# A decoder layer on one core: score shift on VectorE with one 616-column exponential, low parts of the shared network moved, loads and products reordered

**Profiler page.** One profiled execution on the slowest core, in us unless ns is written; L12 is line 12 of the kernel. 1 busy time (PEld: TensorE's weight loads), 2 busy tenths in 40 slices (PEclk: granted clock), 3 DMA queues, 4 the chain that ended last, 5 costly groups with the idle time before them and its releaser, 6 DMA issues.

```text
span 497.5 us, 8299 instructions
## 1 busy us (share of the span) xinstructions
PE 398.5 (80%) x2616; PEld 353.0 (71%) x2616; DVE 315.0 (63%) x705; ACT 211.8 (43%) x554; POOL 177.6 (36%) x160
## 2 busy tenths in 40 slices
PE   4898568788786778768577397895599999999776
PEld 3686457667676677757466296885599999998666
DVE  2758747775668666876874878366265555675652
ACT  2462334465464564366445225062144444433130
POOL 2364522235211622243321558445720005323720
PEclk9899869989999999999877688787799999999997
DMA  8910559220101010010600016101734446635321
GB/s 212 312 25 10 103 139 346 58 26 4 23 0 17 9 18 8 5 21 7 177 1 1 0 36 208 53 24 44 231 105 137 141 149 192 213 107 178 97 86 42
DMA packets 63105, 44.34 MB, mean 89 GB/s; under 512 B 30067, under 2 KB 59875, under 8 KB 63075
## 3 DMA queue, kind: packets, MB, share of 16 engines
q1 hardware_dynamic: 60003, 35.55, 25.9%
q0 software_dynamic: 3072, 8.39, 5.3%
HBM read 22.48 MB, written 20.19 MB: 86 GB/s over the span
## 4 chain that ended last, share of the span: by engine, by line
PE 53%; DVE 18%; ACT 9%; issue 8%; POOL 8%; DMA 3%; SPq 1%; DVEq 0%; POOLq 0%; ACTq 0%
PE psS L292 5%; PE psS L294 5%; PE psS L293 5%; ACT c_exp L652 4%; PE psO L292 4%; PE psO L294 3%; PE psO L293 3%; POOL c_prob L481 3%; PE psM L292 3%; PE psE L1555 3%; PE psM L294 3%; PE psM L293 2%; PE psE L292 2%; PE psE L293 2%; PE psE L294 2%
## 5 line engine op out<-in xcount | busy, mean ns | idle before, releaser
L481 POOL TENSOR_TENSOR c_prob<-c_exp,c_inv 128x616 f32<-128x616 f32 x32 | 43.0, 1371 | 130.8 <-DVE c_inv L1187 70.4
L652 ACT ACTIVATE c_exp<-psS,c_neg_max 128x77 f32<-128x77 f32 x256 | 57.6, 372 | 16.4 <-DVE c_neg_max L1180 15.3
L537 POOL DMA_INDIRECT y_back<-ys_dram,slot_i x32 | 31.5, 983 | 80.4 <-DMA ys_dram<-y_rows 63.9
L1555 PE MATMUL psE<-ident,c_prob 128*128 128x128 f32 x160 | 30.1, 308 | 30.2 <-DVE c_probT_lo L886 18.3
L886 DVE TENSOR_TENSOR c_probT_lo<-psE,c_probT_hi 128x512 fp32r<-128x512 f32 (+1 forms) x48 | 29.7, 619 | 30.5 <-ACT c_probT_hi L581 30.5
L1555 PEld LDWEIGHTS psE<-ident,c_prob 128*128 128x128 f32 x160 | 20.0, 154 | 37.2 <-DVE c_probT_lo L886 29.6
L581 ACT ACTIVATE c_probT_hi<-psE 128x512 fp32r<-128x512 f32 (+1 forms) x48 | 26.0, 542 | 41.1 <-PE psE L1555 41.1
L526 POOL DMA_INDIRECT xs_dram<-xn,slot_i x32 | 32.7, 1023 | 11.7 <-issue 8.3
L1541 PE MATMUL psS<-mask_add,ident_b 128*128 128x308 bf16 x64 | 21.5, 336 | 15.0 <-ACT c_exp L652 10.2
L1185 DVE TENSOR_REDUCE c_sum<-c_exp 128x8 f32<-128x616 f32 x32 | 25.2, 788 | 12.4 <-ACT c_exp L652 12.4
L886 DVE TENSOR_TENSOR hT_lo<-psS,hT_hi 128x512 fp32r<-128x512 f32 x24 | 16.6, 691 | 25.5 <-ACT hT_hi L581 25.5
(11 more groups left out here) (258 smaller groups left out, 1364.5 us busy)
## 6 DMA issues: line engine op xcount, KB each, us to landing
xs_dram<-xn SPq DMA_DIRECT2D x2, 3072.0 KB, 15.9
xs_rows<-xs_dram SPq DMA_DIRECT2D x24, 256.0 KB, 3.5
ys_dram<-y_rows SPq DMA_DIRECT2D x24, 256.0 KB, 2.3
e_w_lo<-in_L_ffn_ew SPq DMA_DIRECT2D x16, 256.0 KB, 4.7
x<-in_x SPq DMA_DIRECT2D x1, 1536.0 KB, 8.3
s_raw<-in_L_ffn_sw SPq DMA_DIRECT2D x3, 512.0 KB, 9.2
out_x<-x SPq DMA_DIRECT2D x3, 512.0 KB, 3.6
vb<-v_dram SPq DMA_DIRECT2D x64, 20.0 KB, 2.1
```

The lines of the kernel that those rows point to most:

```text
L481: g.tensor_tensor(c_prob[:, f, 0:KEYS, :].rearrange("p k h -> p h k"), c_exp[:, f, :, :], rep(c_inv[:, f, :], 2, [P, HT, KEYS]), ALU.mult) ...
L537: g.indirect_dma_start(out=y_back[:, t % ROWS_BACK, k, :], out_offset=None, in_=ys_dram[h], in_offset=bass.IndirectOffsetOnAxis(ap=slot_i[ ...
L652: last = a.activation(c_exp[:, f, h, :], psS[:, 2 * f + h // HB, (h % HB) * KEYS:(h % HB) * KEYS + KEYS], ACT.Exp, bias=c_neg_max[:, f, h: ...
L1555: last = t_.transpose(psE[:, (g - 4 * n) * P:(g - 4 * n + 1) * P], c_prob[:, f, c * KROWS:(c + 1) * KROWS, :].rearrange("p k h -> p (k h)" ...
```

**Old kernel.**

- profiled execution: 499.29 us, span 497.5 us
- TensorE matmul busy: 398.5 us (80%)
- VectorE busy: 315.0 us (63%)
- ScalarE busy: 211.8 us (43%)
- GpSimd busy: 177.6 us (36%)
- mean granted TensorE clock: 0.911 of full speed
- chain that ended last, by engine: PE 53%, DVE 18%, ACT 9%, issue 8%, POOL 8%, DMA 3%

**Task.**

```python
x = x + causal_softmax((n(x) @ Wq) @ (n(x) @ Wk).T / 16) @ (n(x) @ Wv)
# cross attention: 16 heads of 16, 77 context keys, biases, an output projection
x = x + softmax(qh @ kh.T / 4, masked) @ vh ... @ cWo.T + cbo
# feed forward: a shared gated network and 8 experts, 2 for each token
xf = n(x)
shared = (silu(xf @ sw1) * (xf @ sw3)) @ sw2            # 256 -> 512 -> 256
routed = sum over the token's 2 experts of gate * (gelu(xf @ ew1[e]) @ ew2[e])
x = x + shared + routed
```

**Change tried.** Four things are changed.

1. Cross-attention scores: VectorE, behind the maximum, adds the negated maximum to the scores in two instructions of 308 columns, from PSUM into c_exp. ScalarE then makes one exponential of 616 columns in place, in SBUF. TensorE's next scores wait for the subtraction and no longer for the exponential.
2. The low parts of the shared network's hidden layer for chunks 0 and 1 move from GpSimd to VectorE (act32 and hT as before); GpSimd sends the rows without them between.
3. The loads of sorted rows wait for the fourth hidden product of chunk 0 (and for the scattered rows), and no longer for the shared output of chunk 1. TensorE's waits ahead of the expert steps are moved behind the first transposes.
4. TensorE makes the first hidden product of the next chunk ahead of the shared output of the one before, for chunks 0 to 1 and 2 to 3; the combining of returned rows on VectorE is spread over the last two chunks.

```diff
@@ sync
-            sp.wait_ge(y_done, 4)
+            sp.wait_ge(sh_done, FT)
             for j in range(ROWS_IN + 2):
                 load_block(j)
@@ gpsimd
-            def shared_lo(c, u):
-                pool.wait_ge(sh_hi, nth(FT, c, u))
-                g.tensor_tensor(hT.lo[:, u, :], act32[:, u % 2, 1, :], f32(hT.hi[:, u, :]), ALU.subtract).then_inc(sh_lo, 1)
...
             send_rows(0)
-            shared_lo(0, 0)
             send_rows(1)
-            shared_lo(0, 1)
             rstd_of(OWN_STATS + 3)
...
+            for t in range(2, NT):
                 send_rows(t)
@@ scalar
             def exps(p, t, f):
-                n = 2 * t + f
-                act.wait_ge(xs_max, nth(8, p, n))
-                if t > 0 or not first_pair(p):
-                    act.wait_ge(xs_norm, nth(8, p, n - 2))
-                for h in range(HT):
-                    last = a.activation(c_exp[:, f, h, :], psS[:, 2 * f + h // HB, (h % HB) * KEYS:(h % HB) * KEYS + KEYS],
-                                        ACT.Exp, bias=c_neg_max[:, f, h:h + 1])
-                last.then_inc(xs_exp, 1)
+                act.wait_ge(xs_sub, nth(8, p, 2 * t + f))
+                a.activation(c_exp[:, f, :, :], c_exp[:, f, :, :], ACT.Exp).then_inc(xs_exp, 1)
@@ vector, shift
                 d.reduce_max(c_neg_max[:, f, :].rearrange("p (j h) -> p j h", j=2), s, AX, negate=True).then_inc(xs_max, 1)
+                if t > 0 or not first_pair(p):
+                    dve.wait_ge(xs_norm, nth(8, p, n - 2))
+                else:
+                    dve.wait_ge(v_lo_c, B // 2)
+                dve.wait_ge(xs_max, nth(8, p, n))
+                for j in range(2):
+                    h = slice(HB * j, HB * j + HB)
+                    last = d.tensor_tensor(c_exp[:, f, h, :], s[:, j, :, :],
+                                           rep(c_neg_max[:, f, h], 2, [P, HB, KEYS]), ALU.add)
+                last.then_inc(xs_sub, 1)
@@ vector, shared network of chunks 0 and 1
             shared_mul(0, 0)
             norm_stats(OWN_STATS + 3, 3)
+            shared_lo(0, 0)
             shared_mul(0, 1)
             block_experts(0)
+            shared_lo(0, 1)
...
@@ vector, shared network of chunks 2 and 3
             shared_mul(2, 2)
+            combine(HNT)
             shared_lo(2, 2)
             shared_mul(2, 3)
+            combine(HNT + 1)
             shared_lo(2, 3)
-            for t in range(HNT, HNT + TP):
-                combine(t)
+            shared_mul(3, 0)
+            combine(HNT + 2)
+            combine(HNT + 3)
             add_shared(2)
...
@@ tensor, scores
-                    pe.wait_ge(xs_exp, nth(8, p, 2 * t + f - 2))
+                    pe.wait_ge(xs_sub, nth(8, p, 2 * t + f - 2))
@@ tensor, feed forward
             router(2)
+            shared_hidden(1, 0)
             shared_out(0)
...
-            pe.wait_ge(sh_mul, 2 * FT)
-            pe.wait_ge(y_added, 4)
-            pe.wait_ge(ew1_lo, NE)
-            experts = {0: experts_of(0), 1: experts_of(1)}
             block_transpose(0)
             block_transpose(1)
+            pe.wait_ge(sh_mul, 2 * FT)
+            pe.wait_ge(ew1_lo, NE)
             block_hidden(0, experts[0])
...
-            for c in (2, 3):
-                for u in range(FT):
-                    shared_hidden(c, u)
-                shared_out(c)
+            for u in range(FT):
+                shared_hidden(2, u)
+            shared_hidden(3, 0)
+            shared_out(2)
+            for u in range(1, FT):
+                shared_hidden(3, u)
+            shared_out(3)
```

More of the change, by code:

```diff
@@ L253, in build @@
         kb_loaded, vb_loaded = ([sem(f"{w}b_loaded{b}") for b in range(2)] for w in "kv")
-        xs_done, xs_max, xs_exp, xs_sum, xs_inv, xs_norm = (
-            sem(n) for n in ("xs_done", "xs_max", "xs_exp", "xs_sum", "xs_inv", "xs_norm"))
+        xs_done, xs_max, xs_sub, xs_exp, xs_sum, xs_inv, xs_norm = (
+            sem(n) for n in ("xs_done", "xs_max", "xs_sub", "xs_exp", "xs_sum", "xs_inv", "xs_norm"))
         et_done, et_hi, et_lo = sem("et_done"), sem("et_hi"), sem("et_lo")
@@ L842, in _ @@
             expert_weights_hi(9)
-            expert_weights_hi(10)
+            shared_act(1, 0)
             ffn_tokens_hi(3, 0)
             ffn_tokens_hi(3, 1)
-            shared_act(1, 0)
-            expert_weights_hi(11)
+            expert_weights_hi(10)
             shared_hi(1, 0)
             logits_out(3)
+            expert_weights_hi(11)
             logits_exp(1)
@@ L874, in _ @@
                     block_hi(j + 1)
-            for c in (2, 3):
-                for u in range(FT):
-                    shared_act(c, u)
-                    shared_hi(c, u)
+            for u in range(FT):
+                shared_act(2, u)
+                shared_hi(2, u)
+            for u in range(FT):
+                shared_act(3, u)
+                shared_hi(3, u)
         @block.vector
@@ L1325, in _ @@
             sums(LAST, 2, 0)
-            shift(LAST, 3, 0)
             probs_lo(LAST, 1, 1)
@@ L1329, in _ @@
             probs_lo(LAST, 1, 2)
+            shift(LAST, 3, 0)
             sums(LAST, 2, 1)
@@ L1353, in _ @@
             norm_stats(OWN_STATS + 3, 3)
+            shared_lo(0, 0)
             shared_mul(0, 1)
             block_experts(0)
+            shared_lo(0, 1)
             shared_mul(0, 2)
             ffn_tokens_lo(2)
+            shared_lo(0, 2)
             norm_apply(OWN_STATS + 3, 3, xn3[3])
             shared_mul(0, 3)
+            expert_weights_lo(0)
+            shared_lo(0, 3)
+            shared_mul(1, 0)
             gate_values(0)
-            expert_weights_lo(0)
+            ffn_tokens_lo(3)
             add_shared(0)
-            ffn_tokens_lo(3)
-            shared_mul(1, 0)
+            shared_lo(1, 0)
+            shared_mul(1, 1)
             expert_weights_lo(1)
-            expert_weights_lo(2)
-            expert_weights_lo(3)
-            shared_mul(1, 1)
+            shared_lo(1, 1)
+            shared_mul(1, 2)
             choose_values(1)
-            expert_weights_lo(4)
-            shared_mul(1, 2)
+            shared_lo(1, 2)
+            shared_mul(1, 3)
             choose_experts(1)
-            expert_weights_lo(5)
-            shared_mul(1, 3)
+            shared_lo(1, 3)
             places(1)
-            expert_weights_lo(6)
+            for e in range(2, 5):
+                expert_weights_lo(e)
             add_shared(1)
-            expert_weights_lo(7)
+            for e in range(5, NE):
+                expert_weights_lo(e)
             block_tokens_lo(0)
@@ L1397, in _ @@
             shared_mul(2, 2)
+            combine(HNT)
             shared_lo(2, 2)
             shared_mul(2, 3)
+            combine(HNT + 1)
             shared_lo(2, 3)
-            for t in range(HNT, HNT + TP):
-                combine(t)
+            shared_mul(3, 0)
+            combine(HNT + 2)
+            combine(HNT + 3)
             add_shared(2)
[L1404 to L1407, removed]
+            shared_lo(3, 0)
+            shared_mul(3, 1)
+            combine(HNT + 4)
+            shared_lo(3, 1)
+            shared_mul(3, 2)
+            combine(HNT + 5)
+            shared_lo(3, 2)
+            shared_mul(3, 3)
+            combine(HNT + 6)
+            shared_lo(3, 3)
+            combine(HNT + 7)
             add_shared(3)
@@ L1594, in shared_hidden @@
                     pe.wait_ge(sw_lo, 3)
-                    pe.wait_ge(xs_exp, 8 * PAIRS)
+                    pe.wait_ge(xs_sub, 8 * PAIRS)
                 if u >= 2:
@@ L1804, in _ @@
             transpose_x3(3, 1)
-            shared_hidden(1, 0)
+            shared_hidden(1, 1)
             router(3)
-            shared_hidden(1, 1)
             shared_hidden(1, 2)
             shared_hidden(1, 3)
+            experts = {0: experts_of(0), 1: experts_of(1)}
             rank(1)
             shared_out(1)
-            pe.wait_ge(sh_mul, 2 * FT)
-            pe.wait_ge(y_added, 4)
-            pe.wait_ge(ew1_lo, NE)
-            experts = {0: experts_of(0), 1: experts_of(1)}
             block_transpose(0)
             block_transpose(1)
+            pe.wait_ge(sh_mul, 2 * FT)
+            pe.wait_ge(ew1_lo, NE)
             block_hidden(0, experts[0])
@@ L1822, in _ @@
             hidden_transpose(0)
+            pe.wait_ge(y_added, 4)
             pe.wait_ge(ew2_lo, NE)
```

**After the run.** The edit saved 4.2% of the run time.

The changed kernel takes 478.54 us (median of four runs, 476.57 to 480.76) against 499.56 us for the kernel before: a ratio of 0.9584, 95% interval 0.9530 to 0.9637. It is 21 us faster; 10 us had been forecast, and the time lies only 0.5 us inside the range of 478 to 500 us. The rest of this document asks which of the four changes brought more than their share.

A forecast was written before the change was run, and what follows sets the result against it. In the chunk loop nothing was taken as full: TensorE leads in a ring of handovers. Shift, early load, low parts and last chunks summed to 499.2 - 2 - 4 - 2 - 2 = 489.2 us; predicted 489, range 478 to 500.

The forecast's parts named there:

- The shift, forecast at 2 us: Chunk loop: adds on VectorE and one exponential replace eight; 0.5 us less in each of four passes, 2 us.
- 0.2 us shorter as said: Handover in each half of the chunk loop: about 0.2 us shorter at most with two adds and one exponential.
- VectorE's extra 25.6 us: Chunk loop: VectorE gets 0.8 us more in each of 32 halves, ScalarE 1.05 us less; nearly cancelling on the path.
- PSUM was said to be free 0.8 us earlier: Chunk loop: TensorE's waits for the exponential, 2.2 and 1.8 us of a pass, shrink as PSUM frees 0.8 us earlier.
- The shared low parts, forecast at 2 us: Feed-forward stage: GpSimd's low part of 1.27 us becomes a VectorE one of about 0.69 us; 2 us gained.
- the price of GpSimd's chain: Feed-forward stage: low parts no longer alternate with row sends on GpSimd; 2 us of that chain counted.
- The early load, forecast at 4 us: Feed-forward stage: first sorted rows' load, 3.42 us, leaves the path behind the shared output; with moved waits 4 us.
- The last two chunks, forecast at 2 us: End of feed-forward: a hidden product ahead of the shared output and the combines spread give some 2 us.
- The other side: Chunk loop: all VectorE additions on the path, ScalarE returning a third: 17 us added, 508 us; slower by over 0.5% given 0.16.

**Why the prediction was right in its direction and short by half.**

**The main cause.** The kernel became 21 us faster because TensorE's waits on handovers in the feed-forward stage went away (7.2 us ahead of the first two shared outputs, 4.4 us for the first sorted rows, and 2.8 us ahead of the third shared output), and not chiefly through the exponential. Each part alone in the kernel before measured 2.5 us (the shift on VectorE with one exponential), 5.8 us (the shared low parts on VectorE, with the order that goes with them), 5.9 us (early sorted loads and later waits) and 4.8 us (the order of the last two chunks). They sum to 19.0 us of the 20.8 us (1 - 0.9584 of 499.56) that all together measure: the parts add up within their intervals, and 16.5 of the 19.0 us are in the feed-forward stage. In the traces of before and after, 15.6 of the 21.8 us between the spans lie there too. The forecast of 10 us was half of that, and the time lies within the stated range by 0.5 us only, which is luck as much as judgement.

**The shift, forecast at 2 us: near in size, though not by its own account.** Alone it measured 2.5 us (interval 1.1 to 3.9); taken out of the changed kernel it was worth 4.8 us, with intervals that hold the smaller number too. The prices of the instructions held: one exponential of 616 columns, put at 0.75 us, took 0.716 us; the two adds, put at 0.80 us, took 0.86 us. From the maximum to the finished exponentials it was 1.80 us before and 0.86 + 0.72 = 1.58 us after, 0.2 us shorter as said. The view that VectorE's extra 25.6 us would nearly cancel ScalarE's relief was near: 27.6 us came in, VectorE went from 63% to 70% busy, and a small gain was left. PSUM was said to be free 0.8 us earlier; from the prediction's own 1.80 and 0.80 us that is 1.0 us, and it measured 1.80 - 0.86 = 0.94 us.

The forecast laid the 2 us on the passes of the chunk loop, 0.5 us each. In the traces three passes took 162.1 or 162.2 us in four kernels with the old attention code (the kernel before, and it with each of the other three parts alone); with the shift they took 159.1 us (changed kernel) and 160.7 us (shift alone), so 0.5 to 1.0 us a pass, and against the changed kernel without it (163.7 us) 1.5 us. Two terms were missing: a stretch ahead of the loop that was 3.3 us shorter, and a last chunk's attention that was no shorter (57.2 against 56.6 us) and with the shift alone took 61.0 us at a mean granted clock of 0.64, where the kernel before had 0.73. That these nearly cancel when the shift stands alone is luck.

The Trainium skill (VectorE: DVE Perf Modes, section "The TRN2 errata — SBUF-src ops pay a fixed extra latency per instruction") says that the latency of SBUF falls between instructions, so that a large tile pays once and many small ones each time. Here the eight exponentials read PSUM and the single one reads SBUF, so it is no like-for-like test, but the trace agrees in direction: eight instructions of 77 columns cost 1.80 us, one of 616 columns 0.716 us. The same section gives (N + 151)/0.96 ns for a float32 add of two tensors, from which 478 ns is the estimate for 308 columns; the trace has 473.

**The shared low parts, forecast at 2 us: too small.** Moved alone, with the orders that go with them, they gave 5.8 us. The step that failed was the price of GpSimd's chain. The prediction named it and its alternation with the row sends, and put 2 us on it without looking at the wait that it caused: TensorE waited 7.2 us in two waits ahead of the two shared outputs, and with the low parts on VectorE (0.68 us each) both waits were gone. The first, 4.4 us, was GpSimd's turn: from the second on, each low part stood behind a pair of row sends of about 1 us each. The second, 2.8 us, was not: GpSimd stood idle for 2.66 us, and the input came late because VectorE made the router's choice first. One step of that choice, a conversion of 64 columns, took 1.74 us while a low part ran on GpSimd and 0.18 us with the low parts moved. How the 5.8 us divide between the moved low parts and the new order of VectorE is not shown, since no run had one without the other. A wait of the waiting engine was the price to take, not the duration of the instruction that ended it.

**The early load, forecast at 4 us: nearly right.** The wait of TensorE for the first rows was 4.4 us, and it left. With the early load and the moved waits alone the kernel gained 5.9 us (interval 3.8 to 8.0); in its trace the first transpose of sorted rows comes 4.6 us earlier and the first gelu 6.2 us earlier, where the later waits had moved too. Why the second number is larger was not taken apart. Together with the low parts some was given back: from the end of the attention to the first gelu the two parts alone save 6.8 and 6.2 us, and the changed kernel saves 64.4 - 54.1 = 10.3 us of these 13.0. There VectorE has become the holdup, with 1.80 us of expert weights ahead of the first rows' low part, for which TensorE now waits 2.5 us.

**The last two chunks, forecast at 2 us: too small, mostly by the clock.** The new order alone gave 4.8 us. The order itself gives 2.9 us in the traces, near the forecast: of TensorE's two waits ahead of the shared outputs, 5.9 us, one of 2.9 us is left. The other 2.7 us had no term in the sum: the same 48 matmuls of the last shared output took 8.6 us before, with the clock at 0.54 in their first 6 us, and 5.9 us after, at 1.00. Four traces have the old order. In all of them TensorE was busy for the 12 us ahead of the last wait and then waited 3.1 us, and the clock behind it was low in two (0.54 and 0.55) and full in two. In all four traces with the new order, where TensorE was as busy and the wait was 2.9 us, it was full. So the low clock is no fixed cost of the old order, and eight traces are too few to say that the new order prevents it.

**The other side.** The fear was that VectorE's adds would all come onto the path and make 508 us. They did not: with the adds alone in the kernel before, it became 2.5 us faster. In the loop VectorE had gaps, busy 36 to 39 of each 55 us before the change and 45 after.

**What one pair of traces would have told.** The attention ended 6.2 us earlier in the trace of the changed kernel. 3.3 us of that are a stretch before the first loop pass where TensorE had half its clock before and more after. With the shift taken back from the changed kernel the stretch is just as short (12.1 against 12.2 us, and 15.5 before). Yet the other three traces without the shift have 15.5 us there, and the other two with it 11.9 and 12.9 us. One pair would have given all of it to the shift, and one counterexample would have given none of it; the eight traces leave it open.

**What to carry to other kernels.**

Price the removal of a handover by the wait of the engine that waits, read from its own row, and not by the instruction that ends the wait: where an engine alternates between two kinds of work, the wait is a whole turn. Then look whether that engine was really what came last: a second wait on the same row had its cause one step further back. A gap of TensorE was followed by a low clock in some executions (2.7 us for the last shared output) and not in others, so look at the granted clock of the stretch behind a gap before and after, and don't credit a change with what one execution's clock did: time the part alone as well, and read the clock of all its runs. Moving 27.6 us of work onto an engine that was busy 63% cost less than it gave here, but look for what now stands ahead of the next stage's first instruction.

**What the runs showed that was not expected.**

The granted clock falls at different places in executions of the same instructions. From 66 to 74 us it was 0.50 in the kernel before, with the low parts moved alone and with the early loads alone, and 0.51 with the new order of the last chunks alone. It was 1.00 in the changed kernel with the shift taken back, whose attention code is that of the kernel before; the stretch there took 15.5 or 12.1 us. In the three traces with the shift it was 0.79, 0.83 and 0.86. In the last shared output it was 0.54, 0.55 or 1.00 with one and the same order of that stage. Each of these is worth about 3 us, as much as one of the four parts of the change. The Trainium skill (TensorE: Matmul & The Clock Gate, Part 1, on the HAM clock gate) says that activity releases the throttle, and that the number of slow matmuls varies from run to run of one kernel. It says the second of the start of a kernel; the stretches above vary in the same way in the middle of one.

Small steps of VectorE took long while GpSimd made a low part of 512 columns. Three of them in the kernel before, of 64, 16 and 8 columns, took 1.74, 1.93 and 0.99 us, each ending within 0.06 us of the end of the GpSimd instruction; with the low parts on VectorE they took 0.19, 0.18 and 0.17 us in the changed kernel. So work on GpSimd can lengthen VectorE's path with no semaphore between them, and moving it away gives that back too. What holds the small steps up was not tested further.
